# A four-stage kernel on one core: Toeplitz tiles loaded as quarters and copied twice, two passes moved from GpSimd to VectorE, and another order of the attention operands' transfers

**Profile.** One profiled execution on the slowest core, in us unless ns is written; L12 is line 12 of the kernel. 1 busy time (PEld: TensorE's weight loads), 2 busy tenths in 40 slices (PEclk: granted clock), 3 DMA queues, 4 the chain that ended last, 5 costly groups with the idle time before them and its releaser, 6 DMA issues.

```text
span 1461.5 us, 29125 instructions
## 1 busy us (share of the span) xinstructions
PE 1208.4 (83%) x11006; PEld 611.2 (42%) x11103; DVE 887.3 (61%) x2048; ACT 844.6 (58%) x1057; POOL 268.3 (18%) x569
## 2 busy tenths in 40 slices
PE   4896548890579989999998999999999999999963
PEld 3453347670235434433443443344334344334421
DVE  4825873339664654685566568557565845855445
ACT  0231124451565777587667757867776875777750
POOL 2000050004011122121212211211221221222210
PEclk9997869996579999999999999999999999999985
DMA  8989279902392048008304801830560291075000
GB/s 151 203 156 214 27 148 203 197 1 49 92 140 27 14 88 119 2 13 154 60 14 96 118 1 38 143 48 13 113 102 2 70 130 29 13 133 73 2 17 10
DMA packets 121007, 117.72 MB, mean 81 GB/s; under 512 B 73452, under 2 KB 90107, under 8 KB 120713
## 3 DMA queue, kind: packets, MB, share of 16 engines
q1 hardware_dynamic: 116820, 115.31, 43.7%
q10 hardware_dynamic: 3733, 0.60, 0.3%
q0 software_dynamic: 320, 0.04, 0.0%
HBM read 88.07 MB, written 22.95 MB: 76 GB/s over the span
## 4 chain that ended last, share of the span: by engine, by line
PE 37%; DVE 11%; issue 8%; ACT 8%; DMA 5%; SPq 3%; POOL 2%; POOLq 0%; DVEq 0%; ACTq 0%
PE b_pso L1984 13%; PE b_pss L1960 10%; ACT b_pb L2110 6%; PE b_psm L2011 3%; DMA qk_parts_b<-b_qs 3%; DMA b_qop<-bound_part 3%; PE b_psm L2041 2%; PE b_psm L2027 2%; POOL b_pb L2150 2%; PE b_psm L1943 1%; PE b_psm L2020 1%; DVE b_rq L2233 1%; SPq L1895 1%; PE b_psm L2023 1%; SPq L1894 1%
## 5 line engine op out<-in xcount | busy, mean ns | idle before, releaser
L2110 ACT ACTIVATE b_pb<-b_pss 128x1024 f32<-128x1024 f32 (+2 forms) x736 | 659.7, 934 | 261.3 <-PE b_pss L1960 181.0
L1984 PE MATMUL b_pso<-b_pb,b_vop 128*32 128x77 f32 (+4 forms) x5376 | 374.7, 385 | 19.5 <-POOL b_pb L2150 15.2
L2150 POOL TENSOR_SCALAR_AFFINE_SELECT b_pb<-b_pb 128x256 f32<-128x256 f32 (+1 forms) x544 | 221.7, 424 | 821.2 <-ACT b_pb L2110 816.2
L1960 PE MATMUL b_pss<-b_qop,b_kop 128*128 128x512 bf16 (+3 forms) x1439 | 318.6, 327 | 31.3 <-DMA b_qop<-bound_part 10.9
L1960 PEld LDWEIGHTS b_pss<-b_qop,b_kop 128*128 128x128 bf16 x1536 | 124.0, 100 | 209.8 <-ACT b_pb L2110 98.2
L1984 PEld LDWEIGHTS b_pso<-b_pb,b_vop 128*32 128x32 f32 x5376 | 112.6, 109 | 194.1 <-issue 167.1
L2318 DVE TENSOR_TENSOR b_ofm<-b_pso,b_mk 128x512 f32<-128x512 f32 (+1 forms) x96 | 51.7, 538 | 136.5 <-PE b_pso L1984 135.5
L918 PE MATMUL psc<-tz,ub 128*64 128x128 f32 x1152 | 80.2, 284 | 45.0 <-DVE tz L1030 36.2
L2011 PEld LDWEIGHTS b_psm<-w_mixer,b_ofm 128*128 128x128 f32 (+1 forms) x576 | 68.8, 186 | 64.3 <-DVE b_ofm L2318 31.8
L918 PEld LDWEIGHTS psc<-tz,ub 128*64 128x64 f32 x1152 | 71.9, 141 | 53.2 <-DVE ub L1026 33.9
L2194 DVE COPY b_ot<-b_psm 128x336 f32<-128x336 f32 (+1 forms) x96 | 39.9, 416 | 82.6 <-PE b_psm L2011 81.0
(11 more groups left out here) (420 smaller groups left out, 1511.9 us busy)
## 6 DMA issues: line engine op xcount, KB each, us to landing
b_qop<-qk_parts_b SPq DMA_DIRECT2D x192, 144.0 KB
tz<-taps SPq DMA_DIRECT2D x64, 304.0 KB, 9.5
x<-in_x SPq DMA_DIRECT2D x16, 1024.0 KB, 13.4
qk_parts_b<-b_qs SPq DMA_DIRECT2D x16, 864.0 KB, 5.1
b_kop<-qk_parts_b SPq DMA_DIRECT2D x192, 36.0 KB
b_mk<-b_mskf SPq DMA_DIRECT2D x128, 36.0 KB, 4.9
qk_parts_b<-b_ks SPq DMA_DIRECT2D x8, 432.0 KB, 4.0
n_late<-id_d SPq DMA_DIRECT2D x1, 2400.0 KB, 9.6
```

Of the source, the lines that this page charges most:

```text
L1960: mm = pe.matmul(pss[:, u % 2, b, col:col + w], lhs, qop[:, n, e, q0:q0 + w], start=True, stop=True, skip_group_check=True)
L1984: mm = pe.matmul(pso[VW * ee:VW * (ee + 1), (3 * n + x) % 2, q0 - QT * x:q0 - QT * x + w], vop[0:r, j, n, :], pb[0:r, slot_, b, cc:cc + w] ...
L2110: nc.scalar.activation(pb[:, s % PB, 0:nb, 0:w], pss[:, s % 2, 0:nb, 0:w], ACT.Exp, scale=float(HD) ** 0.5).then_inc(exped, 1)
L2150: ins = pool.affine_select(out=v_, in_=v_, compare_op=ALU.is_ge, fill=0.0, base=0, pattern=pat, channel_multiplier=-1)
```

**Starting point.**

| what | value |
|---|---|
| median of three runs | 1468.18 us |
| the profiled execution: its own time, and its span | 1463.23 us, 1461.5 us |
| busy over the span: TensorE, VectorE, ScalarE, GpSimd | 83%, 61%, 58%, 18% |
| convolution: first and last Toeplitz transfer issued | 187.3 us, 283.2 us |
| convolution: first Toeplitz matmul, last one | 196.2 us, 295.0 us |
| window 230 to 270 us: DMA share, GB/s, TensorE busy, VectorE, ScalarE | 1.03, 202, 32.80 us, 14.98 us, 18.67 us |
| filters that TensorE ran back to back at full clock: starts | 217.26, 218.35, 219.44 us |
| next use of TensorE behind the convolution that waits for VectorE's preparations (L935) | 310.81 us |
| attention layer: first instruction, first TensorE work, first exponential | 369.0 us, 371.96 us, 416.36 us |
| attention layer, before period 1: operands' transfers of head 0 (L1894) begin | 404.19 us |

**Task.**

```python
h = concatenate([tokens(x), text(x_txt)], axis=1)
h = h + attn(layernorm(h));  h = h + ffn(layernorm(h))

def attn(x):                              # the convolution layer
    K = dplr_kernel(...)                  # 64 filters, one for each channel
    h1 = irfft(rfft(x, 2L) * rfft(K, 2L)) [:L]
    y1 = gelu(h1 + D * x)
    y2 = gelu(y1 @ W_fc.T + b_fc) + x
    return (y2 - mean(y2)) / sqrt(var(y2) + 1e-05) * ln_g + ln_b

def ffn(x):                               # the attention layer, b n e s t d: batch, head, set, row, row, feature
    sx = einsum('bsh,ndh->bnsd', x, hl_w) + hl_b
    q = einsum('bnsd,neod->bneso', sx, wq);  k, v = ...
    att = softmax(einsum('bnesd,bntd->bnest', q, k) * d ** 0.5 + causal)
    out = where(sx == 0, 0, einsum('bnest,bntd->bnesd', att, v))
    gs = softmax(einsum('bnsf,nef->bnse', out, gate_w) + gate_b)
    hn = layernorm((out * gs).sum(sets) + resid)
    ...                                   # two dense layers of width 16, norm, gate
```

**Patch.** In the convolution a transfer brings 32 shifted rows, a little longer, to the quarter `home(k)` of the partitions; one copy makes 64 rows of them and a second, which waits for the first, makes 128. VectorE and ScalarE keep their slots. The copy to `ul` and the addition to `hh` leave GpSimd and stand on VectorE behind the loop. In the attention layer ScalarE sets the constant rows of `xt`, and TensorE waits for them only before the first projection; the keys' constant rows are set later. On SyncE's queue the keys of head 0 are sent to the operand as soon as they are written, the first half of the queries (heads 0 and 1) goes to memory and from there to the operand before the second half is written.

```diff
--- before.py
+++ after.py
@@ -849,6 +849,8 @@
     NI = D // (2 * HC)
     BY_DVE, BY_ACT = (0, 2, 3, 4, 6), (1, 5, 7)
     block_at = lambda x: (x + 7) * B
+    QR = P // 4
+    home = lambda k: QR * (k % 4)
     with ExitStack() as ctx:
         sb = lambda n, s, d=F32: ctx.enter_context(nc.sbuf_tensor(n, s, d))
         ps = lambda n, s: ctx.enter_context(nc.psum_tensor(n, s, F32))
@@ -863,7 +865,7 @@
         warm = sb("warm", [P, 1])
         ub = sb("ub", [P, 2, HC, 24 * B])
         foldm = sb("foldm", [P, NG])
-        tz = sb("tz", [P, 2 * HC, LP + D])
+        tz = sb("tz", [P, 2 * HC, LP + 3 * QR])
         wb = sb("wb", [P, 2, D])
         y1 = sb("y1", [P, NG, P // 2])
         psc = ps("psc", [P, 2, HC, P])
@@ -873,11 +875,24 @@
         dve = sem("u_steps")
         s_tz = [sem(f"taps{k}_loaded") for k in range(2 * HC)]
         tz_ok = [sem(f"taps{k}_doubled") for k in range(2 * HC)]
+
+        def second(k):
+
+            r = home(k)
+            d = QR if r % D == 0 else -QR
+            at = QR * (r // QR % 2)
+            return tz[r + d:r + d + QR, k, at:at + LP + D], tz[r:r + QR, k, at + d:at + d + LP + D]
+
+        def other_half(k):
+
+            r = home(k)
+            s, d = (0, D) if r < D else (D, -D)
+            return tz[s + d:s + d + D, k, r:r + LP], tz[s:s + D, k, r + d:r + d + LP]
         s_f = sem("fold_loaded")
         ub_ok = [sem("u0_copied"), sem("u1_copied")]
         cdone = [sem(f"conv{k}_done") for k in range(2 * HC)]
         cout = [sem("conv0_copied"), sem("conv1_copied")]
-        mh_ok, ul_ok, hl_ok, warm_ok = sem("mh_ready"), sem("residual_ready"), sem("sum_ready"), sem("gelu_loaded")
+        mh_ok, half_a = sem("mh_ready"), sem("half_copied")
         wt, wb_ok, turned, y1_ok, fdone, zg, centred, squared, h_ok, h_out, prepared, psw_out = (sem(x) for x in (
             "w_turned", "w_ready", "y_turned", "y1_ready", "fc_done", "fc_gelu", "z_centred", "z_squared", "h2_ready", "h2_stored", "prepared", "psw_copied"))
         fv, fr = sem("f_var"), sem("f_rstd")
@@ -896,7 +911,7 @@
 
                         sp.wait_ge(cdone[k], it + 1)
                         c0 = it * (2 * HC) + k
-                        sp.dma_start(tz[0:D, k, :], bass.AP(krev_d.tensor, krev_d.offset + c0 * KREV, [[1, D], [1, LP + D]])).then_inc(s_tz[k], 16)
+                        sp.dma_start(tz[home(k):home(k) + QR, k, :], bass.AP(krev_d.tensor, krev_d.offset + c0 * KREV, [[1, QR], [1, LP + 3 * QR]])).then_inc(s_tz[k], 16)
                 for q in range(NQ):
                     sp.wait_ge(h_ok, q + 1)
                     for b in range(2 * q, 2 * q + 2):
@@ -912,7 +927,7 @@
                             pe.wait_ge(ub_ok[g], it + 1)
                             pe.wait_ge(cout[g], it + 1)
                         pe.wait_ge(tz_ok[k], it + 1)
-                        taps_at = lambda dl: tz[:, k, LP - P - P * dl:LP - P * dl]
+                        taps_at = lambda dl: tz[:, k, home(k) + LP - P - P * dl:home(k) + LP - P * dl]
                         for dl, half in ((0, 0), (2, 1), (1, 0), (4, 1), (3, 0), (6, 1), (5, 0), (8, 1), (7, 0)):
                             o = block_at(1 - dl)
                             pe.matmul(psc[D * half:D * half + D, g, c, :], ub[:, g, c, o:o + D], taps_at(dl),
@@ -952,11 +967,13 @@
             def _(act):
                 act.dma_start(foldm[:], t["c_foldm"]).then_inc(s_f, 16)
                 act.wait_ge(mh_ok, 1)
-                nc.scalar.activation(warm[:], mh[:, 0:1], ACT.Gelu).then_inc(warm_ok, 1)
+                nc.scalar.activation(warm[:], mh[:, 0:1], ACT.Gelu)
 
                 def double(k, n):
                     act.wait_ge(s_tz[k], n * 16 + 16)
-                    nc.scalar.copy(tz[D:P, k, 0:LP], tz[0:D, k, D:]).then_inc(tz_ok[k], 1)
+                    nc.scalar.copy(*second(k)).then_inc(half_a, 1)
+                    act.wait_ge(half_a, n * len(BY_ACT) + BY_ACT.index(k) + 1)
+                    nc.scalar.copy(*other_half(k)).then_inc(tz_ok[k], 1)
 
                 def outputs(g, n, c0):
                     act.wait_ge(cdone[g * HC + HC - 1], n + 2)
@@ -999,10 +1016,6 @@
             def _(pool):
                 pool.memset(mh[:], -0.5).then_inc(mh_ok, 1)
                 pool.wait_ge(mh_ok, 1)
-                pool.tensor_copy(ul[:], ut[:].rearrange("p d a b -> p (a b) d")).then_inc(ul_ok, 1)
-                pool.wait_ge(ul_ok, 1)
-                pool.tensor_tensor(hh[:], hh[:], bmid(w.lnb[:], NG), ALU.add).then_inc(hl_ok, 1)
-                pool.wait_ge(hl_ok, 1)
 
                 def root(q):
                     c = slice(GQ * q, GQ * q + GQ)
@@ -1027,8 +1040,13 @@
                         for k in range(g * HC, g * HC + HC):
                             if k in BY_DVE:
                                 v.wait_ge(s_tz[k], it * 16 + 16)
-                                cp(tz[D:P, k, 0:LP], tz[0:D, k, D:]).then_inc(tz_ok[k], 1)
-
+                                cp(*second(k)).then_inc(dve, 1)
+                                v.wait_ge(dve, it * len(BY_DVE) + BY_DVE.index(k) + 2)
+                                cp(*other_half(k)).then_inc(tz_ok[k], 1)
+
+                ch.n += NI * len(BY_DVE)
+                ch.done(cp(ul[:], ut[:].rearrange("p d a b -> p (a b) d")))
+                ch.done(tt(hh[:], hh[:], bmid(w.lnb[:], NG), ALU.add))
                 v.wait_ge(wt, 1)
                 ch.step(nc.vector.memset(wb[:], 0.0))
                 ch.step(cp(wb[0:D, 0], psw[0:D, 0:D]))
@@ -1048,8 +1066,6 @@
                 v.wait_ge(wt, 3)
                 cp(w.backm[0:D, D:], psf[0:D, 1, 0:NH * NH]).then_inc(psw_out, 1)
 
-                v.wait_ge(ul_ok, 1)
-
                 def centre(q):
                     v.wait_ge(zg, NT * q + NT)
                     ch.step(tt(pair(z, q), pair(z, q), pair(ul, q), ALU.add))
@@ -1086,7 +1102,6 @@
                     inverse_root(nc, ch, xst[:, 3], xst[:, 2], xst[:, 1])
                     ch.step(tt(w.xn[:], w.xn[:], bcast(xst[:, 3], D), ALU.mult))
 
-                v.wait_ge(hl_ok, 1)
                 centre(0)
                 centre(1)
                 variance(0)
@@ -1732,7 +1747,7 @@
         bound = sb("b_bound", [HE, LP])
         mt = sb("b_mt", [HE, LP], BF16)
         good = sb("b_good", [P, 3])
-        kons = sb("b_kons", [P, 3])
+        kons = sb("b_kons", [P, 4])
         bad = sb("b_bad", [P, 2])
         flag = sb("b_flag", [P, 1], I32)
         pb = sb("b_pb", [P, PB, UB, QT])
@@ -1875,24 +1890,41 @@
                         sp.wait_ge(parts, c * 9 + 3)
                         sp.sem_inc(sp_passed, 1)
                         sp.dma_start(qk[:, 2 * P:2 * P + D, :].rearrange("t r q -> r t q"), ks[:]).then_inc(spilled, 16)
-                        sp.wait_ge(parts, c * 9 + 9)
+                        def queries(n):
+                            for i, qp in enumerate(TERMS_Q):
+                                sp.dma_start(qop[HD * i:HD * i + HD, n], qk[qp, D * n:D * n + D].rearrange("(e o) q -> o e q", o=HD)).then_inc(placed[n], 16)
+
+                        def keys(n):
+                            for i, kp in enumerate(TERMS_K):
+                                sp.dma_start(kop[HD * i:HD * i + HD, n], qk[kp, 2 * P + HD * n:2 * P + HD * n + HD]).then_inc(placed[n], 16)
+
+                        spill_q = lambda g: sp.dma_start(qk[:, P * g:P * g + P, :].rearrange("t r q -> r t q"), qs[:, :, g, :]).then_inc(spilled, 16)
+
+                        sp.wait_ge(spilled, c * 48 + 32)
                         sp.sem_inc(sp_passed, 1)
-                        for g in range(2):
-                            sp.dma_start(qk[:, P * g:P * g + P, :].rearrange("t r q -> r t q"), qs[:, :, g, :]).then_inc(spilled, 16)
+                        if att:
+                            sp.wait_ge(scored, p * NUB + NU)
+                            sp.sem_inc(sp_passed, 1)
+                        keys(0)
+                        sp.wait_ge(parts, c * 9 + 8)
+                        sp.sem_inc(sp_passed, 1)
+                        spill_q(0)
                         sp.wait_ge(bound_ok, 3 * c + 3)
                         sp.sem_inc(sp_passed, 1)
                         sp.dma_start(mt_, mt[:]).then_inc(bound_spilled, 16)
-                        sp.wait_ge(spilled, c * 48 + 64)
+                        sp.wait_ge(spilled, c * 48 + 48)
                         sp.sem_inc(sp_passed, 1)
                         for n in range(NH):
-                            if att:
+                            if att and n:
 
                                 sp.wait_ge(scored, p * NUB + (n + 1) * NU)
                                 sp.sem_inc(sp_passed, 1)
-                            for i, (qp, kp) in enumerate(zip(TERMS_Q, TERMS_K)):
-                                r = slice(HD * i, HD * i + HD)
-                                sp.dma_start(qop[r, n], qk[qp, D * n:D * n + D].rearrange("(e o) q -> o e q", o=HD)).then_inc(placed[n], 16)
```

(31 more changed lines are left out.)

**Forecast.** The prediction took the convolution to be bound by its transfers. Gains of 22 us there, 9 at the attention layer's start and 9 at the period boundaries summed to 40 us, giving 1429 us, range 1412 to 1446.

**Outcome.** The edit saved 3.0% of the run time.

The changed kernel takes 1422.43 us (median of four runs, 1421.58 to 1424.14), the kernel before 1466.81 us in the same comparison (1463.3 to 1469.33). The ratio is 0.9701 with a 95% interval of 0.9677 to 0.9724: about 44 us less.

What follows compares the result with a forecast made beforehand.

Steps and rivals of the forecast that it cites:

- 22 in the convolution: Convolution stage: a loop of 78 us instead of 99 and a start 3 us earlier, ending about 22 us sooner.
- 9 at the start of the attention layer: Attention layer's start: 2.8 us without two memsets, another 6 us from keys off the queue and half a spill.
- 9 at the boundaries between its periods: Seven period boundaries: TensorE idled 10.9 us for the last operand; about 6 us of lead each returns 9 us.
- Transfers bound the convolution: Toeplitz loop: both copying engines wait for transfers, 12.3 us for eight filters; halved rows need about 6.5 us.
- The inputs' copy waited for GpSimd: Convolution: the copy should take 0.3 us, took 6.74 and 9.92 us, returning when each GpSimd pass ended.
- the earlier start: Convolution's start: 3 us earlier without the inputs' copy of 6.74 us.
- the second stall: Convolution: the inputs' copy of 9.92 us, which returned when GpSimd's second pass ended; no separate gain was given.
- The new pace of the loop: Toeplitz loop: copies become the limit, ScalarE 9.1 us, VectorE 8.9; with coupling of slots 9.8 us for eight filters.
- VectorE's two passes cost nothing: Behind the convolution's loop: some 10 us on VectorE fit before TensorE needs its preparations 15 us later.
- The memsets: Attention layer's start: TensorE starts without two memsets of 1.03 us before it, 2.8 us earlier.
- ScalarE's constants would hold the first scores: Attention layer's start: first scores come another 6 us forward until ScalarE's constants hold them, 9 us in all.

Runs made afterwards that it cites:

- the quarters alone: Kernel before with only the 32-row quarter transfers and their two copies; GpSimd's passes and attention layer as before: 1458.43 us beside 1469.04, ratio 0.9904.

**Why the prediction was right.**

The forecast was 1429 us with a range of 1412 to 1446; 1422.43 us was measured. The gain was forecast as 40 us (22 in the convolution, 9 at the start of the attention layer, 9 at the boundaries between its periods) and came out as 44. The main cause of the gain is the convolution stage, which became 28.5 us shorter (181.7 to 153.2 us from its first transfer to the attention layer). Two limits were lifted at once: halving the transferred rows took the loop off the DMA engines (share 1.03 to 0.39), and taking two passes off GpSimd took 16 us of standstill off VectorE. The other 12 to 18 us came in the attention layer: with its edits alone the kernel took 1453.23 us beside 1469.04, 16 us less by these medians and 20 by the recorded ratio of that comparison (0.9866). The convolution's edits were not run together without them, so its 28.5 us are read from the profiles; 28.5 and 16 make the 44 of the whole.

- **Transfers bound the convolution: right.** With the passes moved and the transfers left at 64 rows, the DMA share stayed at 1.03 and the stage gained only 3.5 us of the 28.5. With the quarters alone it gained 14.1 us.
- **The inputs' copy waited for GpSimd: right, now shown.** Written as a reduction, the same 288 columns took 0.45 us beside GpSimd's pass, and the plain copy behind it stood for 6.24 us until that pass ended. In the run with the quarters alone a Toeplitz copy took 10.37 us beside GpSimd's 10.40 us. By the Trainium skill, "SBUF — State Buffer", section "Who interferes with whom", copies in a 2-port mode and GpSimd's operations take the shared port pair for a whole instruction and the later one blocks fully, while a reduction never contends; these durations agree.
- **Its cost was not priced by itself.** The forecast took 3 us for the earlier start and let the second stall (9.92 us before) vanish in the average pace of the new loop. With quick transfers both stalls were worth 14.4 us (93.5 us from the first transfer to the last Toeplitz matmul with the passes on GpSimd, 79.1 without), with slow ones 3.5 us.
- **The new pace of the loop was mis-sized.** The forecast added 0.7 us for coupling to the busiest engine's 9.1 us, 9.8 us for eight filters. The whole loop took 74.8 us from first to last matmul, 9.35 us for eight, and inside it TensorE waited only 1.6 us. So the chained copies of one slot lay beside the matmuls of others. That is 3.6 us of the 6.5 by which the stage beat the forecast 22. Another 1.4 us is the start (4.5 us from first transfer to first matmul instead of 8.9, where 3 us were taken), and the rest, 1.4 us, was in the forecast's own terms, which made 23.4 (98.8 - 78.4 + 3) and were written down as 22.
- **VectorE's two passes cost nothing: right.** They took 9.46 us and VectorE was ready 7.4 us before TensorE's next need. From the end of the loop to the attention layer it is 73.7 us before and 73.8 us after.
- **Start of the attention layer: 9 us forecast, 7.6 measured, with a wrong reason inside.** The first exponential came at 39.8 us into the layer instead of 47.4. The memsets were worth 2.9 us (put back alone, 42.7 us), as forecast. The split of the queries was worth 3.2 us (undone alone, 43.0 us); the remainder, 1.5 us, is left for the keys' transfers, was not tried alone, and is no more than the scatter of this start between profiles (38.6 to 40.0 us in three with the same code). This is the step of the forecast that failed: it said that ScalarE's constants would hold the first scores. With them deferred ScalarE was ready 6 us earlier and the scores started no sooner: the transfers of head 0's operand hold them, whose last completion stands 0.1 us before the scores.
- **Boundaries between periods: 9 us forecast.** TensorE's waits for the operand (10.9 us in the kernel before) vanished. From first to last exponential the profiles give 4.4 us, but the kernel before had a quick profile: the mean of four profiles with the old order is 1000.6 us and of six with the new one 990.4 us, 10.2 us apart. The forecast counted only the idling. A gap also cost clock: behind the first one, 3.2 us long, TensorE was granted 0.50 for 5.7 us. The clock also explains why the old order's profiles spread over 10 us. Between the first and the last exponential they have 12.0, 28.6, 29.7 and 19.5 us at 0.50 (times of 994.6, 1002.9, 1004.8 and 1000.0 us). With half of that taken off, as an estimate of the work lost, they stand at 988.6 to 990.3 us. The six profiles with the new order have 7.3 to 20.5 us at 0.50 and stand at 981.7 to 986.4 us by the same estimate. So of the 10.2 us between the means some 6.4 us are time at full clock and 3.8 us are clock.
- **Which part of the order freed the boundaries.** With the whole write of the queries as before and only the keys sent ahead, TensorE's score matmuls waited 0.4 us in all for that operand over the periods. So sending the keys ahead suffices there; the split of the queries pays once, before period 1.

**What to carry to other kernels.**

Two limits that cover for each other are worth more lifted together than the sum of each alone (17.6 us singly, 28.5 us together), so price an edit with the other limit already gone. Look for instructions whose duration is many times that of their equals and which end with another engine's instruction: an idle table won't show them, since a blocked instruction counts as busy (6.74 us for a copy of 0.31). Before deferring or moving work that seems to hold a start, list every condition of that start with its own time; the one removed here (6 us of ScalarE) was not the last. Before halving a transfer to gain time, look at its last completion and not at its bytes.

**What the hardware showed that was not expected.**

- A plain f32 copy on VectorE stands still for as long as a GpSimd pass runs (0.31 us became 6.74 us, 0.75 us became 10.37 us), while a reduction (0.45 us) and a memset (1.34 us, as without GpSimd's pass) run on beside it.
- Before period 1, writing one half of the query parts (864 KB) took 6.0 us until the next transfer could be issued, both halves (1728 KB) 6.1 us. The half was nearly done after 3.7 us (15 of its 16 completions); the last completion came 2.2 us later. One period on, the same half was done after 3.7 us altogether.
- A gap of 3.2 us on TensorE was followed by 5.7 us at a granted clock of 0.50. Between the first and the last exponential the profiles with the old order have 12.0 to 29.7 us at that level, and half of the difference, 9 us, is most of the 10 us by which their times differ.
- Transfers to 32 partitions landed in 2.6 us whether the destinations were spread over four quarters or all on the same 32 partitions; 64 rows took 9.5 us on the median, 3.7 times as long for twice the bytes, at a DMA share of 1.03; the quickest of them landed in 3.9 us.
